# Second-layer attention: the mask as 24 contraction rows, maxima over two PSUM regions, value blocks in pairs

**Profile.** One profiled execution on the slowest core, in us unless ns is written; L12 is line 12 of the kernel. 1 busy time (PEld: TensorE's weight loads), 2 busy tenths in 40 slices (PEclk: granted clock), 3 DMA queues, 4 the chain that ended last, 5 costly groups with the idle time before them and its releaser, 6 DMA issues. The chain is left out here.

```text
span 2289.3 us, 39770 instructions
## 1 busy us (share of the span) xinstructions
PE 1812.0 (79%) x11300; PEld 1117.4 (49%) x11300; DVE 1413.9 (62%) x2718; ACT 1200.6 (52%) x1688; POOL 496.8 (22%) x804
## 2 busy tenths in 40 slices
PE   1599999999999999742935719999999995473993
PEld 1366666666666666432832303334343333343993
DVE  4267677766676777551554438888788763522665
ACT  1478878787787777411622203656566563221441
POOL 0111211111122111105410011222122222074441
PEclk9999999999999999855966657999999997586996
DMA  4656666665566666041224541332233212611224
GB/s 167 148 143 148 156 157 156 158 148 143 143 150 157 156 156 153 30 103 50 59 65 171 179 134 32 62 57 48 48 61 61 43 20 92 76 55 48 61 60 130
DMA packets 158933, 239.46 MB, mean 105 GB/s; under 512 B 21691, under 2 KB 107932, under 8 KB 158205
## 3 DMA queue, kind: packets, MB, share of 16 engines
q1 hardware_dynamic: 148102, 222.90, 40.2%
q0 software_dynamic: 6592, 13.56, 1.8%
q10 hardware_dynamic: 4160, 2.10, 0.3%
HBM read 87.18 MB, written 50.17 MB: 60 GB/s over the span
## 5 line engine op out<-in xcount | busy, mean ns | idle before, releaser
L1012 ACT ACTIVATE a_p<-a_score 128x1024 f32<-128x1024 f32 (+3 forms) x384 | 300.5, 810 | 246.3 <-PE a_score L1029 242.3
L1118 DVE TENSOR_REDUCE a_mx<-a_misc 128x1 f32<-128x512 f32 (+3 forms) x768 | 376.5, 550 | 79.9 <-PE a_misc L1060 53.8
L438 ACT ACTIVATE a_p<-a_score 128x1024 f32<-128x1024 f32 (+3 forms) x384 | 290.6, 809 | 182.7 <-PE a_score L464 179.8
L1057 PE MATMUL a_misc<-a_k,a_q 72*128 72x512 bf16 (+3 forms) x768 | 251.7, 349 | 77.1 <-DMA a_v<-values 57.0
L464 PE MATMUL a_score<-a_q,a_kh 128*128 128x512 f32 (+3 forms) x768 | 274.4, 369 | 22.8 <-DMA a_q<-a_stage 19.3
L480 PE MATMUL a_out<-a_p,a_v 128*64 128x512 f32 (+3 forms) x1536 | 291.9, 502 | 0.0
L395 POOL TENSOR_SCALAR_AFFINE_SELECT a_p<-a_p 128x256 f32<-128x256 f32 x256 | 124.0, 514 | 720.2 <-ACT a_p L451 720.2
L451 ACT ACTIVATE a_p<-a_p 128x2560 f32<-128x2560 f32 (+1 forms) x128 | 274.7, 2146 | 1.0
L464 PE MATMUL a_score<-a_q,a_kl 128*128 128x512 f32 (+3 forms) x768 | 254.6, 348 | 0.0
L1029 PE MATMUL a_score<-a_q,a_k 128*128 128x512 bf16 (+3 forms) x768 | 232.6, 329 | 1.5 <-ACT a_p L1012 1.3
L610 DVE TENSOR_TENSOR a_part<-a_part,a_p 128x1024 f32<-128x1024 f32 (+3 forms) x256 | 224.0, 875 | 8.4 <-ACT a_p L451 1.8
(11 more groups left out here) (205 smaller groups left out, 2838.1 us busy)
## 6 DMA issues: line engine op xcount, KB each, us to landing
a_kh<-a_stage SPq DMA_DIRECT2D x128, 256.0 KB, 4.0
a_kl<-a_stage SPq DMA_DIRECT2D x128, 256.0 KB, 4.8
a_q<-a_stage SPq DMA_DIRECT2D x128, 256.0 KB, 5.5
a_xt<-xt SPq DMA_DIRECT2D x32, 512.0 KB
a_q<-qk_parts SPq DMA_DIRECT2D x144, 64.0 KB
a_k<-qk_parts SPq DMA_DIRECT2D x144, 64.0 KB
values<-p_v SPq DMA_DIRECT2D x16, 512.0 KB, 5.3
a_v<-values SPq DMA_DIRECT2D x16, 512.0 KB
```

Of the source, the lines that this page charges most:

```text
L438: nc.scalar.activation(chunk_of(prob[p], c), score_ps[:, c % 2, :, 0:width], ACT.Tanh, scale=scale / clamp).then_inc(tanh_done, 1)
L1012: nc.scalar.activation(prob[s % RING][:, :, 0:width], score_ps[:, s % 2, :, 0:width], ACT.Exp, scale=scale).then_inc(exp_done, 1)
L1057: mm = nc.tensor.matmul(misc[:, bank, 0:keys], q_st[bn][0:ROWS, h, t * P:(t + 1) * P], k_st[bn][0:ROWS, h, key0:key0 + keys], start=True, ...
L1118: nc.vector.tensor_reduce(m[c][:, h, t:t + 1], misc[:, bank, 0:keys], AX_X, ALU.max).then_inc(free, 1)
```

**Starting point.**

- time, median of 3: 2290.28 us (2289.64 to 2291.34)
- profiled execution: time, span: 2291.11 us, 2289.3 us
- busy over the span: PE 79%, PEld 49%, DVE 62%, ACT 52%, POOL 22%
- first product of the stage: at 1364.78 us
- PE, DVE, ACT, POOL busy in 1460 to 1500 us: 39.3, 35.0, 26.0, 10.6 us
- granted TensorE clock there: 1.00

**Task.**

```python
q = (x @ wq).reshape(B, T, H, D)                  # B, T, H, D = 4, 1024, 16, 8
lat = x @ w_down
k = (lat @ wk_up).reshape(B, T, H, D)
v = (lat @ wv_up).reshape(B, T, H, D)
q = _apply_rope(q, cos, sin)
k = _apply_rope(k, cos, sin)
scores = jnp.einsum('bqhd,bkhd->bhqk', q, k) * scale
pages = jnp.arange(T) // PAGE_SIZE                # PAGE_SIZE = 32
allowed = pages[None, :] <= pages[:, None]
scores = jnp.where(allowed[None, None], scores, jnp.finfo(scores.dtype).min)
attn = jax.nn.softmax(scores, axis=-1)
out = jnp.einsum('bhqk,bkhd->bqhd', attn, v).reshape(B, T, E)
return out @ wo
```

**Modification.** The page mask becomes 24 further contraction rows (8 tiles x 3), made once and loaded beside the parts in each of the three buffers; both kinds of product take them, so the mask products and GpSimd's selects are gone. A contraction has 96 or 99 rows. Maxima come from a region of two banks (`wide`) and one of one bank (`narrow`), with one reduction for 2 or 4 heads, 24 a unit; a use waits for the use before it of the same region. Value products run as pairs of chunks, every fourth slot, behind a ring of 8 probability tiles. The rows of a later unit are loaded as soon as the scores of the unit that used the buffer are done, its values as before once the value products are. The normalised output is one operation a half instead of four, with heads laid out by quad.

```diff
+    PAIRS_H = QUAD // 2
+    PRODUCTS = PARTS * PARTS * DH1
+    MASKS = TILES * (P // PAGE - 1)
+    ROWS = PRODUCTS + MASKS
     ROWS_M = ROWS + PARTS
...
-    PV_LAG = 2
+    RING = 8
+    ROUNDS = NCH // 2
+    BUFS = 3
+    WIDE, NARROW = 0, 1
     MAX_SLOTS = 15
-    PIECES = [(h, t, c, c * HALF, min(HALF, (t + 1) * P - c * HALF))
-              for h in range(QUAD) for t in range(TILES) for c in range(2) if (t + 1) * P > c * HALF]
-    EARLY = len(PIECES) // QUAD
-    BUFS = 3
-    BANKS = 3
+    wide_jobs = [(WIDE, (2 * hp, 2 * hp + 2), t, c) for t, c in ((3, 0), (4, 0), (5, 0), (6, 0), (7, 0), (7, 1))
+                 for hp in range(PAIRS_H)] + [(WIDE, (0, QUAD), t, c) for t, c in ((1, 0), (5, 1))]
+    narrow_jobs = [job for t, c in ((0, 0), (4, 1))
+                   for job in [(NARROW, (0, QUAD), t, c)] + [(NARROW, (h, h + 1), t + 2, c) for h in range(QUAD)]]
+    W, N = iter(wide_jobs), iter(narrow_jobs)
+    early_jobs = [next(W if k == "w" else N) for k in "nwwnwwn"]
+    rest_jobs = [next(W if k == "w" else N) for k in "wnwnwnwnwwnwnwnww"]
+    assert len(early_jobs) + len(rest_jobs) == len(wide_jobs) + len(narrow_jobs)
...
-        misc = k.ps("a1_misc", [P, BANKS, HALF])
+        wide_ps = k.ps("a1_wide", [P, 2, HALF])
+        narrow_ps = k.ps("a1_narrow", [P, HALF])
...
             if exists(u + 1):
...
+                jobs = (early_jobs if first else []) + rest_jobs
+                todo = [("max", (1, *job), n == len(jobs) - 1) for n, job in enumerate(jobs)]
...
+                todo.insert(min(9, len(todo)), ("turn_out", 1, None))
+            for n, use in enumerate(todo):
+                slot = n * MAX_SLOTS // len(todo)
+                by_slot[max(slot, 6) if use[0] == "turn_out" else slot].append(use)
+            todo = [("max", (2, *job), False) for job in early_jobs] if exists(u + 2) else []
+            if exists(u + 1):
+                todo.insert(min(2, len(todo)), ("turn_max", None, None))
             if exists(u):
-                by_slot[15].append(("turn_out", 0, None))
...
             if not exists(n):
...
-            kit.ge_apart(sp, pv_chunks, (n - BUFS + 1) * NCH)
-            batch, quad = (n >> 2) & (BATCH - 1), n & (QUADS - 1)
...
+            kit.ge_apart(sp, scored, (n - BUFS + 1) * SLOTS)
...
+        def load_values(sp, n, b3):
+            if not exists(n):
+                return
+            kit.ge_apart(sp, pv_pairs, (n - BUFS + 1) * ROUNDS)
+            sp.dma_start(v_st[b3][:], of(of(v_dram, (n >> 2) & (BATCH - 1)), n & (QUADS - 1))).then_inc(v_loaded[b3], 16)
...
-        def pool_step(pool, u, b3, d3):
-            if not exists(u):
-                return
-            for i in DIAG:
-                for hp in range(2):
...
-                    nc.gpsimd.affine_select(out=blk, in_=blk, compare_op=ALU.is_ge, fill=0.0, base=PAGE - 1,
-                                            pattern=[[0, 2], [PAGE, P // PAGE], [0, PAGE]], channel_multiplier=-1)\
-                        .then_inc(masked, 1)
...
-                    ge(act, pv_chunks, u * NCH + (s // 2 - RING // 2 + 1))
+                    if s % 4 == 0:
+                        ge(act, pv_pairs, u * ROUNDS + (s // 4 - RING // 4 + 1))
...
-                if s == 2:
+                if s == 4:
                     act_out(act, u - 1, 1)
-                if s == 10:
+                if s == 12:
                     act_out(act, u, 0)
...
-            if h2 == 0:
-                ge(pe, exp_done, u * SLOTS + s - 1)
-            h = 2 * hp + h2
-            mm = nc.tensor.matmul(score_ps[:, s % 2, h2, 0:width], k_st[b3][:, h, j * P:(j + 1) * P],
-                                  q_st[b3][:, h, q0:q0 + width], start=True, stop=True)
-            if h2 == 1:
-                mm.then_inc(scored, 1)
...
-        def pe_pv(pe, m, b3, i):
-            half, j, width, _ = CHUNKS[i]
-            wait_prob(pe, m, i, 0)
-            wait_prob(pe, m, i, 1)
...
-            for h in range(QUAD):
...
-            mm.then_inc(pv_chunks, 1)
+            ge(pe, exp_done, u * SLOTS + s - 1)
+            for h2 in range(2):
+                h = 2 * hp + h2
+                mm = nc.tensor.matmul(score_ps[:, s % 2, h2, 0:width], k_st[b3][0:ROWS_M, h, j * P:(j + 1) * P],
+                                      q_st[b3][0:ROWS_M, h, q0:q0 + width], start=True, stop=True)
+            mm.then_inc(scored, 1)
+        def pe_pv(pe, m, b3, pair, loads):
+            if pair == 0:
+                pe.wait_ge(v_loaded[b3], 16 * loads)
+            pe.wait_ge(exp_done, m * SLOTS + 4 * pair + 4)
+            for i in (2 * pair, 2 * pair + 1):
+                half, j, width, _ = CHUNKS[i]
+                if j == 0:
+                    ge(pe, out_evac[1 - half], m + half)
+                last_j = max(c[1] for c in CHUNKS if c[0] == half)
+                for h in range(QUAD):
+                    slot = (2 * i + h // 2) % RING
+                    mm = nc.tensor.matmul(out_ps[h * V_COLS:(h + 1) * V_COLS, HALF - width:HALF],
+                                          v_st[b3][:, j, h, :], prob[slot][:, h % 2, 0:width],
+                                          start=j == 0, stop=j == last_j)
+            mm.then_inc(pv_pairs, 1)
...
-            bank = bank_of(u, at)
-            ge(pe, free, number if isinstance(u, int) and at < BANKS else number - (BANKS - 1))
+            back = back_to_same_region(u, at)
+            if back is not None:
+                ge(pe, free, number - (back - 1))
             if kind == "max":
-                ahead, h, t, c, key0, keys = arg
+                ahead, region, (h0, h1), t, c = arg
                 bn = (b3 + ahead) % BUFS
-                diagonal = key0 + keys == (t + 1) * P
-                mm = nc.tensor.matmul(misc[:, bank, 0:keys], q_st[bn][0:ROWS, h, t * P:(t + 1) * P],
-                                      k_st[bn][0:ROWS, h, key0:key0 + keys], start=True, stop=not diagonal)
-                if diagonal:
-                    mm = nc.tensor.matmul(misc[:, bank, keys - P:keys], identb[:], page_mask[:],
-                                          start=False, stop=True)
+                keys = keys_of(t, c)
+                for h in range(h0, h1):
+                    at_ = (h - h0) * keys if h1 - h0 == QUAD else (h - h0) * HALF
+                    to = narrow_ps[:, at_:at_ + keys] if region == NARROW else \
+                        wide_ps[:, at_ // HALF, at_ % HALF:at_ % HALF + keys]
+                    mm = nc.tensor.matmul(to, q_st[bn][0:ROWS, h, t * P:(t + 1) * P],
+                                          k_st[bn][0:ROWS, h, c * HALF:c * HALF + keys], start=True, stop=True)
...
-                pe.wait_ge(masks_made, 2 + P // PAGE - 1)
...
+                pe.wait_ge(fixed_loaded[0], FIXED)
                 pe.wait_ge(st_loaded[0], 16 * ST_DMAS)
...
-                todo = numb[s][:]
-                for h2 in range(2):
-                    if todo:
-                        kind, arg, last, number, at = todo.pop(0)
-                        pe_use(pe, u, b3, kind, arg, number, at)
-                    if exists(u):
-                        pe_scores(pe, u, b3, s, h2)
-                if s % 2 == 0:
-                    i = s // 2 - PV_LAG
-                    m, c, bm = (u, i, b3) if i >= 0 else (u - 1, NCH + i, (b3 - 1) % BUFS)
+                for kind, arg, last, number, at in numb[s]:
+                    pe_use(pe, u, b3, kind, arg, number, at)
+                if exists(u):
+                    pe_scores(pe, u, b3, s)
+                if s % 4 == 3:
+                    pair = s // 4 - 1
+                    m, c, bm = (u, pair, b3) if pair >= 0 else (u - 1, ROUNDS - 1, (b3 - 1) % BUFS)
                     if exists(m):
-                        pe_pv(pe, m, bm, c)
-                for kind, arg, last, number, at in todo:
-                    pe_use(pe, u, b3, kind, arg, number, at)
...
-                nc.vector.tensor_reduce(m[c][:, h, t:t + 1], misc[:, bank, 0:keys], AX_X, ALU.max).then_inc(free, 1)
+                keys = keys_of(t, c)
+                if h1 - h0 == QUAD:
+                    frm = narrow_ps[:, 0:QUAD * keys] if region == NARROW else wide_ps[:].rearrange("p a k -> p (a k)")
+                    frm = frm.rearrange("p (h k) -> p h k", k=keys)
+                else:
+                    frm = narrow_ps[:, 0:keys].unsqueeze(1) if region == NARROW else wide_ps[:, :, 0:keys]
+                to = m[:, c, h0:h1, t]
+                nc.vector.tensor_reduce(to, frm, AX_X, ALU.max).then_inc(free, 1)
...
-                for t in range(TILES // 2):
-                    rows = to[:, bass.ds(((m >> 2) & (BATCH - 1)) * SEQ + (arg * (TILES // 2) + t) * P + col0, QUAD * DH1)]
-                    ins = nc.vector.tensor_tensor(rows.rearrange("p (h d) -> p h d", d=DH1), turned[:, t, :, 0:DH1],
-                                                  rs[:, t, :].unsqueeze(2).to_broadcast([P, QUAD, DH1]), ALU.mult)
...
+                to = out[:].rearrange("p q t c -> p (q t c)")
```

(96 more changed lines are left out.)

87 lines of the change are left out of this document (33 added, 54 removed).

**Effect.** The kernel now needs 1.2% more time.

The kernel became slower: 2321.56 us (median of 10 runs, 2315.68 to 2326.59) against 2291.74 us of the kernel before (10 runs beside them), a ratio of 1.0117 with a 95% interval of 1.0093 to 1.0141. The profiled execution has a span of 2321.8 us against 2289.3.

A forecast was written before the change was run, and what follows sets the result against it. TensorE sets the pace: 26.7 us of work plus 2.5 us of stalls make 29.2 us a unit instead of 31.7, saving 40 us over 16 units; the start adds some 2, first maxima about 1: 2247 us, range 2220 to 2276.

The forecast's parts named there:

- The mask rows and fewer output operations: Second attention stage: 32 mask products a unit leave TensorE, 1.9 us; VectorE has 2 instead of 8 output products.
- One reduction for two heads: VectorE, second attention stage: 24 instead of 48 reductions, with fewer output products, take its unit from some 28 us to 25.
- The stalls: TensorE in the second attention stage: 2.5 us of stalls a unit allowed, little less than the 3 us before.
- the prediction's sum: TensorE's own work in the second attention stage: about 28.6 us a unit, less 1.9 us of mask products, 26.7 us.
- The prediction's case against its own forecast: Bursts empty ScalarE and VectorE, TensorE waits for both: stalls 5.5 us, unit 32.2, total about 2298; slower by over 0.2%: 0.07.
- The ends of the stage: Second attention stage: its start gives some 2 us, the first unit's maxima about 1 us.
- The clearing of the buffers: Start of the second attention stage: no clearing ahead of the row loads, a gain of some 2 us.

**Why the prediction was wrong.**

The forecast was 2247 us, with a range of 2220 to 2276; the kernel took 2321.56 us. A steady unit is the time from one unit to the next, the mean of 15 intervals. A quiet unit is one of those in the middle, at a granted clock of 1.00 and without the three in which the kernel's loop turns.

**The main cause is the pairing of the value chunks.** It alone costs 47 us: with single chunks and everything else as changed the kernel took 2274.12 us, with pairs 2321.56 us, while the kernel before took 2291.74 us. With three banks for the maxima in place of the two regions, pairs cost 30 us (2311.58 against 2281.62). A gain was there and was outweighed: with single chunks it is 18 us, of 43 forecast.

**The mask rows and fewer output operations: right in sign, smaller in size.** The prediction took 1.9 us a unit off TensorE. With three banks and single chunks put back, a steady unit took 31.2 us against 32.2 us before, so these parts gave 1.0 us together. By quiet units they gave 0.9 us (31.12 to 30.24), so it is the size that was wrong and not a chance stall. The 96 and 99 rows cost nothing visible: a 512-column product takes 384 ns, as before (387).

**One reduction for two heads: right, once bursts are short.** With single chunks a steady unit takes 31.2 us with three banks and 29.8 us with the wide and narrow regions. Only 0.5 us of it is there in quiet units (30.24 to 29.76). The rest comes from the three units in which the loop turns: with three banks VectorE pauses there for 2.2 to 2.3 us, the granted clock falls and the units take 34.2 to 35.5 us; with the two regions they take 30.0. With pairs the regions lose 0.5 us in quiet units (32.29 to 32.82).

**The stalls: the step that failed.** The prediction gave each engine a buffer of about 1.9 us against bursts of 2.0 us and allowed 2.5 us of stalls a unit. It summed each engine's load and set the buffer against the burst, but the wide region is one buffer that both engines hold in turn: 1.29 us of reading and release, 0.64 us of refilling, a cycle of 1.93 us, 14 times a unit, 27 us. That is already as long as TensorE's whole work (26.7 us by the prediction's sum), so nothing may be put on top of it. A burst that is shorter than the reduction (one chunk, 1.06 us, in 1.23 us) nearly hides, and the next reduction follows after 2.08 us. A pair (1.92 us) does not, and it follows after 2.89 us. Measured, the stalls are 32.7 - 26.7 = 6.0 us a unit where 2.5 were allowed; with single chunks they are 29.8 - 26.7 = 3.1 us. TensorE's products stood 32.7 us in 240 us behind wide reductions, and 11.2 us with single chunks. Two runs bear this out: with the wide reductions over half of their keys a unit lost 3.4 us and the kernel took 2264.46 us, about as much as the six bare distances between reductions gave (1.93 to 1.39 us each), while one with a pair stayed at 2.85 us. So each step takes what is longer in it, the cycle or TensorE's own work, and pairs make the steps uneven: some wait for the reduction, others are filled beyond it. With the exponentials over half of their columns the unit stayed at 32.5 us (2313.28 us). The prediction's case against its own forecast, TensorE standing behind empty engines at 32.2 us a unit, gave nearly the right time for the units (32.7 us), but half of its mechanism was wrong: ScalarE was left empty and it cost nothing there.

The Trainium skill (Perfetto Trace Analysis, section Matmuls) says that independent groups of products should rotate through different PSUM banks so that evacuation overlaps the next group; by that rule one wide region is one place to rotate in. This case agrees in the first unit's maxima (35.6 us with the wide and narrow regions, 25.6 us with three banks, the rest as changed), and bounds the rule in the steady units, where with single chunks the two regions were 1.4 us faster than three banks (0.5 us in quiet units). The same page (section Matmul Optimizations) asks for products back to back in batches, since the engine scales power with utilization. Here longer batches did not set the clock: with the two regions it was 1.00 in the middle units with pairs and with single chunks alike, and with three banks three of them had 0.95 with pairs and 0.90 to 0.95 with single chunks.

**The ends of the stage: left out or forecast with the wrong sign.** The prediction expected 3 us of gain there and the profile shows 27 us of loss. First, 8.6 us until the first product. The clearing of the buffers is gone, as forecast, and the row loads start with the stage instead of 9.7 us later; but the fixed rows are issued behind the loads of two units. Issued right behind the first unit's rows they brought the first product from 33.0 to 18.3 us after the start of the stage, and the kernel to 2307.72 us. Second, 9.1 us in the first unit's maxima, where TensorE has no other work to put into the cycle and its granted clock is 0.50 (as before the change): a wide reduction every 2.36 us or so. With three banks this stretch took 25.6 us. Third, 9.6 us in the last stretch. 3 us of it are not a loss: the mark from which it is counted comes two slots earlier in the changed kernel. The last unit has no maxima beside it: TensorE and ScalarE alternate there, and a pair leaves ScalarE empty. The stretch takes 38.9 us with pairs, 31.5 us with single chunks, and 32.6 us with pairs and halved exponentials; from its first exponential on, the last unit takes 26.2, 22.6 and 22.2 us, and 23.5 us before. Here ScalarE does count, as that case against the forecast said.

**What stays open.** Why the mask rows and the output operation gave 0.9 to 1.0 us a unit and not 1.9 was not tried by itself; with three banks and single chunks TensorE's weight loads stood 74.1 of 240 us behind the maxima, nearly as before (76.0). That the fall of the clock and the pause of VectorE before it belong together is read from their order in time, and no run took one of them away. Why pairs cost 2.0 us a quiet unit with three banks as well (32.29 against 30.24) is argued only by VectorE's wait for TensorE, 34.3 against 21.9 us in 240.

**What to carry to other kernels.**

When one buffer is handed back and forth between two engines, add the reading, the release and the refilling into one cycle and set it against the step, before any sum of loads: work of the filling engine is free only if its burst is shorter than the time in which the other engine reads. Merging operations to save fixed costs is sound for the reader (one reduction for two heads) and harmful for the feeder (two value chunks in a row), and the two should be tried apart. Look at the first and last pass of a pipeline by themselves: here they held 27 of the 35 us lost in the stage. And look at single passes before a mean is explained: three slow ones of 15 made a gain of 0.5 us a unit look like 1.4.

**What the runs showed of the hardware.**

A reduction over 1024 elements in two banks took 1224 ns, against 682 ns for 512 in one: 140 ns saved by merging two. The reduction's region was free for TensorE's next product 1.28 us after its start (1516.39 to 1517.67 us), 0.05 us past its end, and a region of 2 x 512 columns could be read 0.64 us after the first product's start.

The order of loads on the one issuing queue set the start: the fixed rows, three loads of at most 192 KB, were followed by the first product after 15.1 us when issued behind two units' loads, and after 9.1 us when issued behind one unit's rows alone; the first product came 33.0 and 18.3 us after the start of the stage.

The granted clock could fall after a pause of under 2 us. With three banks and single chunks it stood at 1.00, TensorE paused for 1.88 us and was busy 1.66 of the 3 us from 1626.3 us, and the clock was 0.51 in the next 3 us and 1.00 again 9 us later; that unit took 35.5 us, its neighbour 30.2, for the same 202 products in the profile. It did not always fall: in the kernel before, pauses of 1.89 and 1.84 us (up to 1527.1 and 1722.0 us) left the clock at 1.00.
